# Self-attention scores with the queries stationary, two heads at a time

## The edit

The scores are computed the other way round: the rotated queries of two heads of one sequence (128 columns, fp32) are stationary and the 64 keys of that sequence move, so queries are on the partitions. `qCS` is laid out so that these 128 columns are contiguous. The copy of the scores, their transposes and their semaphores go; VectorE reads the scores' own banks. An fp32 matmul of the source makes two records in the trace, a transpose one.

```diff
--- before.py
+++ after.py
@@ -138,8 +138,7 @@
         kT = sb("a_kt", [P, GT, HKV, 2, P])
 
         V = sb("a_v", [P, 2, 2, GT, HKV * HD], F16)
-        qCS = sb("a_qcs", [P, 2, 2, REP, GN])
-        st = sb("a_st", [P, 2, 512])
+        qCS = sb("a_qcs", [P, 2, 2, GN // L, REP * L])
         pr = sb("a_pr", [P, 2, 512])
         pT = sb("a_pt", [P, 2, 2, 512], F16)
         a32 = sb("a_a32", [P, 2, REP, P])
@@ -157,7 +156,7 @@
         k_wrap = sem("a_k_wrap")
         v_lo, p_T_lo, a_cp = sem("a_v_lo"), sem("a_p_t_lo"), sem("a_cp")
         q_rope = sem("a_q_rope")
-        s_mm, s_copy, s_tr, s_max, s_sub, s_exp = (sem("a_" + n) for n in ("s_mm", "s_copy", "s_tr", "s_max", "s_sub", "s_exp"))
+        s_mm, s_max, s_sub, s_exp = (sem("a_" + n) for n in ("s_mm", "s_max", "s_sub", "s_exp"))
         s_sum, s_rec, p_ok, p_tr, p_T = (sem("a_" + n) for n in ("s_sum", "s_rec", "p_ok", "p_tr", "p_t"))
         pv, a_hi, a_lo, wo, x_new = (sem("a_" + n) for n in ("pv", "a_hi", "a_lo", "wo", "x_new"))
 
@@ -282,16 +281,6 @@
                         act.wait_ge(k_tr, 8 * i + 2 * j + b + 1)
                         nc.scalar.activation(kT[:, j, 2 * b:2 * b + 2].rearrange("p a c n -> p (a c n)"), B[4 + b][:, :], ACT.Copy).then_inc(k_T, 1)
 
-                def copy_scores(kv):
-                    for u in range(2):
-                        n = 8 * i + 2 * kv + u
-                        act.wait_ge(s_mm, n + 1)
-                        if kv >= 1:
-                            act.wait_ge(s_tr, n - 1)
-                        else:
-                            act.wait_ge(s_tr, 8 * i)
-                        nc.scalar.activation(st[:, u], B[2 + u][:, :], ACT.Copy).then_inc(s_copy, 1)
-
                 def exps(kv, *us):
                     for u in us:
                         act.wait_ge(s_sub, 8 * i + 2 * kv + u + 1)
@@ -337,7 +326,6 @@
                     copy_kT(j)
                     late_weights(*[(6,), (7,), (8, 9)][j - 1])
                 for kv in range(HKV):
-                    copy_scores(kv)
                     if kv == 0:
                         copy_v(2)
                         exps(0, 0, 1)
@@ -412,14 +400,14 @@
                     q = B[h % 2][:, :].rearrange("p (b l) -> p b l", l=L)
                     for c in range(2):
                         table = tabq[:, c, :].unsqueeze(1).to_broadcast([P, GN // L, L])
-                        ins = nc.vector.tensor_tensor(qCS[:, kv % 2, c, r].rearrange("p (b l) -> p b l", l=L), q, table, ALU.mult)
+                        ins = nc.vector.tensor_tensor(qCS[:, kv % 2, c, :, r * L:r * L + L], q, table, ALU.mult)
                     ins.then_inc(q_rope, 1)
 
                 def subtract_max(kv):
                     for u in range(2):
                         n = 8 * i + 2 * kv + u
-                        s = B[4 + u][:, :].rearrange("p (g k) -> p g k", k=L)
-                        dve.wait_ge(s_tr, n + 1)
+                        s = B[2 + u][:, :].rearrange("p (g k) -> p g k", k=L)
+                        dve.wait_ge(s_mm, n + 1)
                         nc.vector.tensor_reduce(out=sm[:, u, 0, :].unsqueeze(2), in_=s, axis=AX.X, op=ALU.max).then_inc(s_max, 1)
                         dve.wait_ge(s_max, n + 1)
                         if kv >= 1:
@@ -567,31 +555,25 @@
                         if kv == 0:
                             pe.wait_ge(k_T, 8 * i + 4 * u + 4)
                         else:
-                            pe.wait_ge(s_copy, 8 * i + 2 * kv + u - 1)
+                            pe.wait_ge(s_sub, 8 * i + 2 * kv + u - 1)
                         for pp in range(2):
                             p = 2 * u + pp
-                            for c in range(2):
+                            for hp in range(REP // 2):
                                 for s in range(2):
-                                    rows = slice(64 * s, 64 * s + 64)
-                                    ins = nc.tensor.matmul(B[2 + u][rows, pp * 256:(pp + 1) * 256], kT[:, p, kv, c, rows],
-                                                           qCS[:, kv % 2, c, :, p * P + 64 * s:p * P + 64 * s + 64], start=c == 0, stop=c == 1)
+                                    o = (2 * pp + hp) * P + s * L
+                                    for c in range(2):
+                                        q = qCS[:, kv % 2, c, 2 * p + s, hp * P:hp * P + P]
+                                        ins = nc.tensor.matmul(B[2 + u][:, o:o + L], q, kT[:, p, kv, c, s * L:s * L + L], start=c == 0, stop=c == 1)
                         ins.then_inc(s_mm, 1)
 
-                def transpose_scores(kv):
+                def transpose_probs(kv):
                     for u in range(2):
                         n = 8 * i + 2 * kv + u
-                        pe.wait_ge(s_copy, n + 1)
+                        pe.wait_ge(p_ok, n + 1)
                         if kv == 0:
                             pe.wait_ge(k_T, 8 * i + 8)
                         else:
                             pe.wait_ge(p_T_lo, n - 1)
-                        for b in range(4):
-                            ins = nc.tensor.transpose(B[4 + u][:, b * P:(b + 1) * P], st[:, u, b * P:(b + 1) * P], ident[:, :])
-                        ins.then_inc(s_tr, 1)
-
-                def transpose_probs(kv):
-                    for u in range(2):
-                        pe.wait_ge(p_ok, 8 * i + 2 * kv + u + 1)
                         for b in range(4):
                             ins = nc.tensor.transpose(B[4 + u][:, b * P:(b + 1) * P], pr[:, u, b * P:(b + 1) * P], ident[:, :])
                         ins.then_inc(p_tr, 1)
@@ -619,7 +601,7 @@
                         if j < 2:
                             pe.wait_ge(q_rope, 16 * i + 15 + j)
                         else:
-                            pe.wait_ge(s_copy, 8 * i + 5 + j)
+                            pe.wait_ge(s_sub, 8 * i + 5 + j)
                     for h in range(h0, h1):
                         if h % REP == 0:
                             pe.wait_ge(a_lo, 16 * i + h + j + 1)
@@ -657,7 +639,6 @@
                     scores(kv)
                     if kv < HKV - 1:
                         project_q(REP * (kv + 1) + 2)
-                    transpose_scores(kv)
                     if kv == 0:
                         project_v(2)
                         project_v(3)
```

## The program it belongs to

```python
q = (x @ Wq).reshape(B, L, H, HD)
k = (x @ Wk).reshape(B, L, HKV, HD)
v = (x @ Wv).reshape(B, L, HKV, HD)
k = jnp.repeat(k, rep, axis=2)
v = jnp.repeat(v, rep, axis=2)
q = q * cos + jnp.roll(q, shift=1, axis=-1) * sin
k = k * cos + jnp.roll(k, shift=1, axis=-1) * sin
attn = jnp.einsum('bhqd,bhkd->bhqk', q, k) / math.sqrt(HD)
attn = jax.nn.softmax(attn, axis=-1)
out = jnp.einsum('bhqk,bhkd->bhqd', attn, v)
return out.reshape(B, L, H * HD) @ Wo
```

## Where the time went without the edit

| | before |
|---|---|
| median time | 1747.93 us |
| profiled execution, time | 1749.27 us |
| its span, mean granted TensorE clock | 1747.5 us, 0.931 |
| busy of the span: TensorE, its weight loads, VectorE, ScalarE, GpSimd | 1554.0, 887.3, 1176.7, 892.3, 868.3 us |
| busy from 60 to 760 us (700 us): TensorE | 676.2 us |
| the same stretch: weight loads, VectorE, ScalarE, GpSimd | 466.3, 452.2, 324.4, 257.8 us |

### One profiled run, no edit

One profiled execution on the slowest core, in us unless ns is written; L12 is line 12 of the kernel. 1 busy time (PEld: TensorE's weight loads), 2 busy tenths in 40 slices (PEclk: granted clock), 3 DMA queues, 4 the chain that ended last, 5 costly groups with the idle time before them and its releaser, 6 DMA issues. The chain is left out here.

```text
span 1747.5 us, 38823 instructions
## 1 busy us (share of the span) xinstructions
PE 1554.0 (89%) x12491; PEld 887.3 (51%) x12491; DVE 1176.7 (67%) x2482; ACT 892.3 (51%) x1765; POOL 868.3 (50%) x975
## 2 busy tenths in 40 slices
PE   6999999999999999957888998988897897699998
PEld 3675757575666666652223222222233564466655
DVE  6758475757667475727787777888786875466643
ACT  4544444453635353525677666777674431355532
POOL 3342424241524243346766766667653788244464
PEclk9999999999999999987888777889898998899999
DMA  6000000000000000012233232232210122433278
GB/s 223 1 2 1 1 0 0 0 0 0 0 0 0 0 0 0 1 39 80 75 101 91 73 99 78 83 104 83 81 56 13 54 78 82 118 113 114 89 134 175
DMA packets 57640, 97.93 MB, mean 56 GB/s; under 512 B 7904, under 2 KB 42720, under 8 KB 57536
## 3 DMA queue, kind: packets, MB, share of 16 engines
q1 hardware_dynamic: 41216, 69.10, 13.7%
q0 software_dynamic: 15312, 27.44, 6.1%
q10 hardware_dynamic: 1024, 0.26, 0.1%
HBM read 69.09 MB, written 27.56 MB: 55 GB/s over the span
## 5 line engine op out<-in xcount | busy, mean ns | idle before, releaser
L970 DVE TENSOR_REDUCE b_mx<-b_bank 128x2 f32<-128x512 f32 x512 | 338.0, 689 | 110.8 <-PE b_bank L1034 107.8
L940 ACT ACTIVATE b_pr<-b_bank 128x512 f32<-128x512 f32 x512 | 294.0, 596 | 148.0 <-PE b_bank L1049 141.7
L1034 PE MATMUL b_bank<-b_kst,b_yst 32*128 32x256 f16 x1024 | 195.6, 307 | 80.7 <-DVE b_mx L970 34.2
L238 POOL TENSOR_TENSOR a_at<-a_a,a_at 128x512 f16<-128x512 f32 x128 | 147.5, 1163 | 220.6 <-ACT a_at L329 220.6
L415 DVE TENSOR_TENSOR a_qcs<-a_bank,a_tabq 128x512 f32<-128x512 f32 x256 | 162.1, 682 | 63.9 <-PE a_bank L107 63.3
L1049 PE MATMUL b_bank<-b_yst,b_kst 32*128 32x256 f16 x1024 | 194.9, 305 | 0.0
L1063 PE MATMUL b_bank<-b_pr,b_vst 128*32 128x256 f32 x2048 | 193.0, 455 | 1.0 <-ACT b_num L926 0.5
L1034 PEld LDWEIGHTS b_bank<-b_kst,b_yst 32*128 32x128 f16 x1024 | 55.4, 95 | 259.9 <-DVE b_mx L970 85.2
L106 PE MATMUL a_bank<-a_wl,a_at 128*128 128x256 f16 x512 | 139.6, 273 | 0.0
L105 PE MATMUL a_bank<-a_wh,a_at 128*128 128x256 f16 x512 | 139.6, 273 | 0.0
L107 PE MATMUL a_bank<-a_wh,a_at 128*128 128x256 f16 x512 | 139.6, 273 | 0.0
(11 more groups left out here) (212 smaller groups left out, 3945.7 us busy)
## 6 DMA issues: line engine op xcount, KB each, us to landing
b_c<-in_ctxS SPq DMA_DIRECT2D x32, 512.0 KB, 6.8
b_y<-y_rows SPq DMA_DIRECT2D x128, 96.0 KB
c_z<-z_slots SPq DMA_DIRECT2D x71, 132.0 KB
x_res<-y_parts POOLq DMA_DIRECT2D x16, 512.0 KB, 6.2
b_wst<-in_wC SPq DMA_DIRECT2D x14, 512.0 KB, 7.2
a_at<-in_wA SPq DMA_DIRECT2D x10, 512.0 KB, 6.9
x_res<-in_x SPq DMA_DIRECT2D x8, 512.0 KB, 8.7
y_rows<-b_y SPq DMA_DIRECT2D x32, 128.0 KB
```

The costliest lines, as they stand in the source:

```text
L238: nc.gpsimd.tensor_tensor(head_cols(aTl, kv, p), a32[:, p % 2], head_cols(aTh, kv, p), ALU.subtract).then_inc(a_lo, 1)
L940: nc.scalar.activation(pr[:, 4 * (t % 2) + ORDER[k], :], B[3 + TURN[t % 2][k]][:, :], ACT.Exp, scale=1.0 / (S_Y * S_C * float(np.sqrt(XD)) ...
L970: nc.vector.tensor_reduce(out=mx[:, t % 4, k::XJ].unsqueeze(2), in_=B[k % 2][:, :].rearrange("p (t l) -> p t l", t=2), axis=AX.X, op=ALU.m ...
L1034: ins = nc.tensor.matmul(B[k % 2][:, q * Q:(q + 1) * Q], yst[rows, r, h, q * P:(q + 1) * P], kst[rows, r, h * Q:(h + 1) * Q], start=True, ...
```

## Measured

The kernel now needs 4.6% more time.

| | before | changed |
|---|---|---|
| median time | 1748.26 us (4 runs, 1743.97 to 1749.22) | 1823.49 us (4 runs, 1815.79 to 1841.72) |
| profiled execution, time | 1749.27 us | 1841.72 us |
| its span, mean granted TensorE clock | 1747.5 us, 0.931 | 1839.9 us, 0.929 |
| busy of the span: TensorE, weight loads | 1554.0, 887.3 us | 1637.4, 1021.4 us |
| busy: VectorE, ScalarE, GpSimd | 1176.7, 892.3, 868.3 us | 1179.1, 856.9, 868.6 us |

The changed kernel is slower: the ratio of the times is 1.046, with a 95% interval of 1.0409 to 1.0511, and the medians differ by 75.2 us.

A forecast was written before the change was run, and what follows sets the result against it. TensorE's queue was taken to bound the self-attention block, with the 128-column fp32 load limiting each score record. 1748 + 82 (longer scores less removed work) - 14 (waits given back) = 1816; predicted 1815 us, range 1702 to 1838.

The forecast's parts named there:

- TensorE bounds block A: Self-attention block, 60 to 760 us: TensorE is busy 676.2 of 700 us, so time added to its queue lengthens the kernel.
- the step's second half: Self-attention block, 60 to 760 us: no copy, reduction or rotation bounds it.
- Removed: Per key head, 32 score records in 3.61 us and eight transposes in 0.87 us go: 4.48 us, 32 times.
- The load limits a record at about 110 ns: Scores: 64 records at 110 ns, set by 128-column fp32 loads, take 7.0 us per key head; +82 us over 32.
- its slope: Fp32 stationary loads: 82 ns for 4 columns and 137 ns for 64 give 0.92 ns per column.
- The rival: Scores: a full-width load may occupy only some 55 ns, 64 records 3.5 us, kernel near 1703 us; chance of faster 0.27.
- The doubt: Against the 55 ns load: the 141 ns loads belong to transposes and may be of another kind, so less likely.
- Given back: Scores-to-probabilities path loses a copy and a transpose: 14 us returns of about 23 us of TensorE's waits in the block.
- The sum: Whole kernel: 1748 + 82 - 14 = 1816 us, predicted as 1815 us; chance of slower 0.69.

## Afterwards

### Why the prediction was right in direction and size, and where it was not

The main cause: the kernel went from 1748.26 to 1823.49 us because in a stretch where TensorE is busy 97% of the time each of the 2048 score records now waits for the load of 128 fp32 stationary columns, 111 ns, where its 64 moving columns need half of that. One key head's scores (a "burst") take 7.09 us where they took 3.61 us. With the copies and transposes removed and the old products kept, in a kernel that only prices the work (its maxima run over the wrong axis), the time was 1721.13 us; the new products alone then lengthen block A, the self-attention, by 104.7 us.

- **TensorE bounds block A, and what its queue gains the kernel pays.** Held. The 32 bursts grew from 117.1 us (a first one of 5.27 us with a wait in it, the others 3.61) to 226.9 us (each 7.09), by 109.8 us; the transposes that went had taken 31.0 us; and TensorE's waits for the probabilities grew by 7.1 us. That makes 85.9 us, and block A grew by 84.7 us. ScalarE lost 35.4 us of work and the kernel got slower. But the step's second half, that no rotation bounds the block, was too strong: a rotation held the maxima, and moving it made block A 9.3 us shorter.
- **Removed: 4.48 us per key head, 3.61 of scores and 0.87 of transposes.** A term was mis-sized, by 3 us in all. The 0.87 us were those of one key head, and the fourth of each group takes 1.26, so the transposes were 31.0 us and not 27.8.
- **The load limits a record at about 110 ns; +82 us.** Held, and the mechanism too. With twice the moving columns in half of the products the burst stayed at 7.08 us. With half the stationary columns and twice the records, the two halves side by side, it fell from 7.09 to 3.88 us, and the kernel took 1752.56 us, the time of before (ratio 1.0012, interval 0.9978 to 1.0046). The Trainium skill, page "TensorE: Matmul & The Clock Gate", section "LDWEIGHTS (loading the stationary operand)", has a load's time grow with its columns, not its rows, as columns / 1.2 ns. For 128 columns that makes an estimate of 107 ns, and this trace agrees with 111 ns. The prediction drew its slope, 0.92 ns a column, from a 4-column load that belongs to a transpose (82 ns). Loads of products alone have 107, 137 and 192 ns for 32, 64 and 128 columns, 0.86 to 0.94 ns a column, so the slope stood, by luck in the choice of row.
- **The rival, a load of 128 columns in 55 ns as the transposes' 141 ns suggested.** Fell. Both kinds of load stand in the changed kernel's trace with the same shape: 192 ns for a product, 141 ns for a transpose. The doubt that they may be of another kind was the right one; a row of another kind of instruction doesn't price this one, however alike its shape. Why a transpose's load is shorter, no run shows.
- **Given back: 14 us of TensorE's waits, as the path loses a copy and a transpose.** This step failed, in its sign. The waits for the normalised probabilities rose from 14.2 to 21.3 us, and did so as well with only the copies and transposes removed. In three key heads of four the copy and the transposes had not been what came last: VectorE starts the maxima 2.71 us behind the scores in either kernel, since a rotation stands ahead of them in its program, and TensorE, with 0.87 us less to do in between, just reached its wait sooner. With the maxima put ahead of that rotation the wait fell to 14.1 us and block A became 9.3 us shorter. In the key head whose timeline was read, ScalarE's exponential came last then, behind copies of earlier outputs in its order.
- **The sum, 1816 us against 1823.49.** It comes out nearer than its parts deserve. For block A it said +68 us where the trace has +84.7 us: the bursts as forecast (+110), the transposes 3 us more than forecast, the waits 7 us up in place of 14 down. The median moved by 75.2 us, and the part behind block A, which the change doesn't touch, varies by more than 10 us between profiled executions (968.7 to 986.3 us over six kernels). That the total came within 8 us is luck in part.

### What to carry to other kernels

Price a matmul by both of its sides: the stationary columns to be loaded and the moving columns; swapping the operands of an fp32 product with a short moving side trades a hidden load for an exposed one. Here two loads of 64 columns side by side cost half of one of 128, so keeping the output in halves, one head each, bought back the whole loss with the new layout kept (1752.56 us), though not more: twice the records brought five stops of about 2 us. And a shorter chain gives nothing back where the engine behind it starts by its own program's order: look at what stands ahead of the reader in its queue before counting the wait as won.

### What the runs showed of the hardware

At a granted clock of 1.00 (2.4 GHz), loads of fp32 stationary operands for products last 107, 137 and 192 ns for 32, 64 and 128 columns, and a transpose's load of 128 columns 141 ns. From 1154 to 1174 us of the changed kernel the granted clock was 0.50 (1.2 GHz), and there the load of 32 columns lasts 141 ns and the transpose's of 128 columns 216 ns. An fp16 load of 128 columns is far cheaper than an fp32 one: in the kernel before, the router's fp16 records with 9 moving columns start 20 to 30 ns apart, each with a load of its own, at a granted clock of 0.50 even (timeline of TensorE):

```profile
1329.99 0.17 PE L105 MATMUL c_bank<-wc_hi,c_zth 128*128 128x9 f16 x1
1330.02 0.17 PE L106 MATMUL c_bank<-wc_lo,c_zth 128*128 128x9 f16 x1
1330.04 0.17 PE L107 MATMUL c_bank<-wc_hi,c_ztl 128*128 128x9 f16 x1
```

The Trainium skill, the same page, section "Weight-path perf modes — Fast Weight Load (FWL) and DoubleRow", has the fast load on only for 128 weights of a type other than fp32. As to the type the trace agrees, with 30 ns or less for fp16 and 111 ns for fp32; no pair of runs here shows the number of weights at work.

A load of 111 ns and a matmul of 128 moving columns, which occupies about 109 ns in the transposes (0.87 us for eight), overlap fully on the full array: with 128 moving columns in half of the score records the distance between starts stayed at 111 ns. Two fp32 loads of 64 columns, on the two halves of the output, run side by side: they start 6 ns apart, and a pair takes 58 ns.
